# Projections of a four-layer cross-attention kernel: x turned tile by tile, units on four turn banks, value weights in two loads

## The chip, the cores and the metric

One core of one Trainium2 chip runs the whole kernel as one launch. The metric is the device time of that launch in microseconds, the median of several runs. TensorE (PE in the rows) multiplies and transposes into PSUM, which has eight banks of 128 x 512 float32. ScalarE (ACT), VectorE (DVE) and GpSimd (POOL) move and reshape data between PSUM and SBUF, and SyncE (SP) issues most of the DMAs. The engines run side by side and meet only at semaphores.

## The reference, cut to what matters

Four gated layers, each a cross-attention and a feed-forward part, act on x (2 x 256 rows of 512) with a context of 2 x 512 rows. Two of the eight parts matter here: the first attention (layer 0) and the last one (layer 3). Both project keys and values from the context; the last also from x itself.

```python
# layer 0: query = layernorm(x); key = value = ctx; rope on queries and keys
q = (query @ wq).reshape(bs, sq, 32, 128).transpose(0, 2, 1, 3)
k = (key @ wk).reshape(bs, sk, 8, 1, 128)      # repeated 4 times over the heads
v = (value @ wv).reshape(bs, sk, 8, 1, 128)
q, k = _apply_rope(q, 0), _apply_rope(k, 0)
attn = softmax(q @ k^T / sqrt(128) + mask)
out = (attn @ v).reshape(bs, sq, 32 * 128) @ wo
...
# layer 3: latents = layernorm(x)
kv = jnp.concatenate([context, latents], axis=1)
q = rms_norm(heads(latents @ Wq), q_norm_w)
k = rms_norm(heads(kv @ Wk), k_norm_w)
v = heads(kv @ Wv)
out = softmax(q @ k^T / sqrt(128)) @ v @ Wo
```

After each part x = x + tanh(gate) * part.

## The kernel before

Every float32 operand of a product is split into two float16 parts, high and low (`pair`), and `three` (lines 648 to 653) issues three matmuls for one product: high x high, high x low, low x high. ScalarE makes the high part by copying, and VectorE or GpSimd makes the low part by subtracting.

`pe_project` and its partners `act_project`, `dve_project` and `pool_project` run twice: for the first attention (`A0`, memory `M0`) and the last (`A3`, memory `M3`). Each engine has its own instruction stream, in the order in which it is written.

- **Key tiles.** The context is eight tiles of 128 rows (`NX` = 8, the first four are batch 0, `NC` = 4). For a tile n, TensorE makes two key products of 12 matmuls (banks 0 and 1) and two value products of 12 (banks 2 and 3), and turns each half of the keys by four transposes into bank 4 or 5 (`BANK_T`, line 703 in the rows). Between product and turn the keys are rotated by VectorE and summed by GpSimd (A0, `dve_rope` and line 1446), or scaled: squares on ScalarE, the root on GpSimd, the product on VectorE (A3). ScalarE and VectorE then write the high and low parts of values and keys (lines 1182 and 1184, 1708 and 1712). The last attention has four more tiles, 8 to 11, made from x (`xT`).
- **Turns.** `pe_turn` transposes a tile of ctx or x (four transposes, line 672) into a bank given by `turn_bank`; `act_turned` (line 1133) and `dve_turned` (line 1617) write the high and low parts of the turned tile into `ctxT` or `xT`. A turn waits until the turn before the last is emptied. In the first attention the four ctx tiles of batch 1 are turned one behind each of tiles 0 to 3, in banks 6 and 7. The normed x (`xn`, from `dve_normed`) is turned in one group, `pe_norm`, ahead of tile 6, in banks 4 and 5.
- **Order on the engines.** `SPANS` (line 150) cuts the tiles in 0 to 2, 3 to 5 and 6 to 7. Behind the first span ScalarE and GpSimd split the query weights, behind the second the output weights (`convert`, lines 1173 and 1440). TensorE waits for all turned ctx ahead of tile 4 (lines 741 and 742), and for the last low part of tile 5 ahead of the turns of x (line 745).
- **Units.** A unit u is the query product of one row tile of x with one group of weights (bank u), followed by the same rotation or scaling and one turn into bank 4 or 5. The four units of the first group stand at the end of `pe_project`; all rotations and low parts of the tiles are waited for first (lines 759 and 760). The attention proper follows, with its own units interleaved.
- **Weights.** `load_attention` issues key and value weights on SP's queue. In the first attention the key weights come as two halves, the value weights as one load of 2 MB (line 530), and the four quarters of the value weights are rounded by ScalarE (line 1160); GpSimd takes the low parts of quarters 0 and 2 (line 1417) and VectorE those of 1 and 3 (`dve_value_weights`, line 1691), ahead of the first rotation.

Of the kernel before, what the change touches and what calls it, by code (L numbers as in the profile page):

```python
# [27 lines left out]
P = 128  # L28
D = 512
NC = D // P  # L30
# [3 lines left out]
NT = B * SQ // P  # L34
# [144 lines left out]
def build(nc, T, out):  # L179
    root = ExitStack()  # L180
    with root:
# [67 lines left out]
        ld_k2 = sem("ld_k2")  # L249
        const_ready = sem("const_ready")  # L250
# [269 lines left out]
        def load_attention(sp, a, m, w, after, afterwards=lambda: None, later=lambda: None):  # L520
# [3 lines left out]
            for x in range(2):  # L524
                halves = w["kv"[x]].rearrange("(c p) n -> p c n", p=P)
                if a is A0 and x == 0:
                    sp.dma_start(m.stage_kv[0][:, 0:2], halves[:, 0:2]).then_inc(s.ld_k, 16)
                    sp.dma_start(m.stage_kv[0][:, 2:4], halves[:, 2:4]).then_inc(ld_k2, 16)
                else:
                    sp.dma_start(m.stage_kv[x], halves).then_inc((s.ld_k, s.ld_v)[x], 16)  # L530
# [129 lines left out]
        def turn_bank(n):  # L660

            return (BANK_O if NC <= n < NX else BANK_T) + n % 2
# [25 lines left out]
        def pe_project(pe, a, m):  # L688
# [46 lines left out]
            if a is A0:  # L735
# [5 lines left out]
                pe.wait_ge(xt_hi, NX)  # L741
                pe.wait_ge(xt_lo, NX)
            with pe.Fori(NC if a is A0 else 1, SPANS[2][0]) as t:
                tile(ctxT, t, t, False)
            pe.wait_ge(s.kv_lo, 4 * SPANS[2][0])
            pe_norm(pe, a.sub, m.xn)
            norm_parts(pe, a.sub, NT - 1)
            with pe.Fori(SPANS[2][0], NX) as t:
                tile(ctxT, t, t, False)
            tiles = NX  # L750
            if a is A3:
                with pe.Fori(0, NT) as t:
# [6 lines left out]
            pe.wait_ge(s.kv_pre, 2 * tiles)  # L759
            pe.wait_ge(s.kv_lo, 4 * tiles)  # L760
            for u in range(NT + 2):
                if u < NT:
                    product(u, tok_cols(xT, u), m.wq, 0).then_inc(s.un_mm, 1)
                v = u - 2
                if v >= 0:
                    pe.wait_ge(unit_ready, v + 1)
                    if v >= 2:
                        pe.wait_ge(s.un_lo, v - 1)
                    turn(BANK_T + v % 2, work[0], v % 2).then_inc(s.un_tp, 1)
# [381 lines left out]
        def act_kv_weights(act, m, which=(0, 1)):  # L1151

            s = m.s
            for x in which:
                loaded, done = ((s.ld_k, s.cv_khi), (s.ld_v, s.cv_vhi))[x]
                act.wait_ge(loaded, 16)
                for c in range(NC):
                    if m is M0 and x == 0 and c == 2:
                        act.wait_ge(ld_k2, 16)
                    act.activation(m.wkv[x][0][:, c, :], m.stage_kv[x][:, c, :], ACT.Copy).then_inc(done, 1)  # L1160

        def act_project(act, a, m):
# [24 lines left out]
            for start, end, then in SPANS:  # L1187
                if then is None:
                    act_norm(act, a.sub)
                first = start  # L1190
                if a is A0 and start < NC:
                    first = min(end, NC)
                    for n in range(start, first):
                        tile(n)
                        act_turned(act, NC + n, ctxT, (NC + n) * P)
                if first < end:
# [948 lines left out]
```

## Time and profile before

| | |
|---|---|
| median of 3 runs | 1481.6 us (1475.63 to 1482.57) |
| the profiled execution | 1486.68 us, of which its span is 1484.8 us |
| TensorE matmuls | 1325.2 us busy, 89% of the span |
| VectorE | 1055.5 us, 71% |
| ScalarE | 699.7 us, 47% |
| GpSimd | 692.3 us, 47% |
| mean granted TensorE clock | 0.951 |

The first attention's tiles and units run from 17.8 us to about 149 us of the span, the last one's from 824 us to about 990 us. Busy time of TensorE counts a matmul longer when its clock is at the lower level, so a high share can hold lost time.

### The profile page before, as it was taken

Reading aid. Unit: us, or ns where it says so; the run is one execution under the profiler, and the core shown is the slowest. Engines: PE = TensorE matmul, PEld = TensorE weight load, DVE = VectorE, ACT = ScalarE, POOL = GpSimd, SP = SyncE. Lnnn points to the kernel's source line nnn. Section 1 sums busy time; section 2 is a strip of 40 time slices with the busy share of each in tenths; the row PEclk is TensorE's granted clock in tenths of the full one; section 3 lists DMA queues with packets and bytes.
Section 4 is the critical chain, followed back from the end, with each engine's and each line's share of the span. In section 5 each row is a group of like instructions: output and inputs, shape, how many; then the busy total and the mean of one; then the engine's idle time right before and its main releaser. Section 6 shows DMA issues by size and latency. Waiting matters only on the chain.

```text
span 1484.8 us, 22937 instructions
## 1 busy us (share of the span) xinstructions
PE 1325.2 (89%) x7050; PEld 681.3 (46%) x7050; DVE 1055.5 (71%) x1999; ACT 699.7 (47%) x1702; POOL 692.3 (47%) x701
## 2 busy tenths in 40 slices
PE   5988899999999756768888998979999999999988
PEld 2444344444444323436655444434455545445454
DVE  5634888889889686768867433348887887888855
ACT  3221444545444232457778344445555555555432
POOL 2322657667665260113324432236665665665531
PEclk9989899999999976779999999989999999999989
DMA  7000577666676430500002000008877767766950
GB/s 271 29 29 0 107 149 136 133 151 143 131 156 114 82 107 5 222 1 2 1 2 113 29 28 29 0 17 183 151 137 173 154 134 174 145 146 133 178 100 29
DMA packets 380047, 149.31 MB, mean 101 GB/s; under 512 B 352153, under 2 KB 353817, under 8 KB 379474
## 3 DMA queue, kind: packets, MB, share of 16 engines
q1 hardware_dynamic: 378498, 147.96, 44.7%
q10 hardware_dynamic: 1488, 0.59, 0.2%
q8 instruction: 32, 0.52, 0.1%
q14 instruction: 29, 0.24, 0.1%
HBM read 63.58 MB, written 1.05 MB: 44 GB/s over the span
## 4 chain that ended last, share of the span: by engine, by line
PE 66%; DVE 13%; issue 8%; ACT 5%; DMA 4%; POOL 3%; SPq 1%; DVEq 0%; ACTq 0%; POOLq 0%
PE PS L651 13%; PE PS L652 13%; PE PS L653 13%; PE PS L864 9%; PE PS L879 6%; DVE arena L1812 3%; PE PS L885 2%; DVE arena L1796 2%; PE PS L828 1%; PE PS L703 1%; POOL arena L1494 1%; PE PS L919 1%; PE PS L997 1%; DMA arena<-x_wv 1%; PE PS L816 1%
## 5 line engine op out<-in xcount | busy, mean ns | idle before, releaser
L651 PE MATMUL PS<-arena 128*128 128x512 f16 (+6 forms) x1164 | 434.0, 374 | 54.8 <-POOL arena L1417 12.5
L652 PE MATMUL PS<-arena 128*128 128x512 f16 (+6 forms) x1164 | 433.7, 374 | 0.0
L653 PE MATMUL PS<-arena 128*128 128x512 f16 (+6 forms) x1164 | 432.4, 373 | 0.0
L1494 POOL TENSOR_SCALAR arena<-arena 128x512 f16<-128x512 f32 (+1 forms) x256 | 280.2, 1095 | 179.2 <-DVE arena L1805 175.6
L1812 DVE SCALAR_TENSOR_TENSOR arena<-arena 128x512 f16<-128x512 f32 (+1 forms) x256 | 272.3, 1064 | 13.8 <-POOL arena L1494 13.1
L864 PE MATMUL PS<-arena 128*128 128x512 f16 x960 | 237.0, 379 | 5.2 <-DMA arena<-arena 5.0
L1264 ACT ACTIVATE arena<-PS,arena 128x768 f32<-128x768 f32 (+1 forms) x192 | 159.1, 828 | 167.7 <-DVE arena L1796 104.2
L1417 POOL TENSOR_TENSOR arena<-arena 128x512 f16<-128x512 f32 (+3 forms) x157 | 194.9, 1253 | 69.2 <-ACT arena L1160 38.4
L651 PEld LDWEIGHTS PS<-arena 128*128 128x128 f16 (+3 forms) x1164 | 117.1, 101 | 192.3 <-issue 59.0
L1796 DVE TENSOR_REDUCE arena<-PS 128x1 f32<-128x768 f32 (+1 forms) x192 | 165.1, 861 | 47.3 <-PE PS L653 46.4
L653 PEld LDWEIGHTS PS<-arena 128*128 128x128 f16 (+3 forms) x1164 | 117.1, 101 | 128.1 <-issue 14.2
L652 PEld LDWEIGHTS PS<-arena 128*128 128x128 f16 (+3 forms) x1164 | 116.8, 100 | 124.2 <-issue 11.6
L1264 ACT ACTIVATE arena<-arena 128x512 f32<-128x512 f32 x128 | 92.2, 720 | 144.9 <-DVE arena L1793 144.6
L864 PEld LDWEIGHTS PS<-arena 128*128 (+1 forms) x960 | 93.3, 98 | 97.5 <-issue 10.1
L879 PE MATMUL PS<-arena 128*128 (+1 forms) x512 | 122.2, 382 | 12.5 <-ACT arena L1251 11.0
L1675 DVE TENSOR_TENSOR arena<-PS,arena 128x512 f32<-128x512 f32 x56 | 38.4, 686 | 76.8 <-POOL arena L1423 76.8
L1143 ACT ACTIVATE arena<-PS 128x128 f32<-128x128 f32 x224 | 58.7, 278 | 67.2 <-PE PS L653 57.9
L1793 DVE CUSTOM_DVE_ANT_0 arena<-PS,arena 128x512 f32<-128x512 f32 x128 | 87.4, 684 | 2.6 <-issue 1.7
L1421 POOL TENSOR_TENSOR arena<-arena 128x4 f32<-128x4 f32 x56 | 11.4, 204 | 161.0 <-ACT arena L1143 161.0
L1473 POOL TENSOR_TENSOR arena<-arena 128x512 f32<-128x512 f32 x32 | 54.1, 1690 | 62.3 <-DVE arena L1670 62.3
L879 PEld LDWEIGHTS PS<-arena 128*128 128x128 f16 x512 | 48.4, 98 | 73.1 <-ACT arena L1251 19.2
L1182 ACT ACTIVATE arena<-PS 128x512 f32 (+1 forms) x40 | 23.9, 597 | 118.7 <-PE PS L653 118.7
(196 smaller groups left out, 1742.9 us busy)
## 6 DMA issues: line engine op xcount, KB each, us to landing
arena<-x_wq SPq DMA_DIRECT2D x16, 1024.0 KB, 6.0
arena<-x_wo SPq DMA_DIRECT2D x16, 1024.0 KB, 6.4
arena<-x_wv SPq DMA_DIRECT2D x2, 2048.0 KB, 14.8
arena<-arena SPq DMA_TRANSPOSE x256, 3.7
arena<-f_up SPq DMA_DIRECT2D x1, 4096.0 KB, 13.7
arena<-f_down SPq DMA_DIRECT2D x1, 4096.0 KB, 24.6
arena<-ctx SPq DMA_DIRECT2D x2, 1024.0 KB, 12.8
arena<-x_wk SPq DMA_DIRECT2D x2, 1024.0 KB, 10.0
```

The lines of the kernel that those rows point to most:

```text
L651: pe.matmul(ps, lh, rh, start=first, stop=False)
L652: pe.matmul(ps, lh, rl, start=False, stop=False)
L653: return pe.matmul(ps, ll, rh, start=False, stop=last)
L864: last = pe.matmul(PS[:, BANK_O, :], m.V[step == 2][:, tile_of(b, c), bass.ds(j * P, P)], PT[step == 3][:, c, :], start=step == 1 and c == ...
L879: pe.matmul(PS[:, BANK_Y, :], m.O[0][:, h, :], m.wo[x][:, par + h, :], start=h + x == 0, stop=False)
L1143: last = act.activation(work[1][:, ring, h * P:(h + 1) * P], PS[:, bank, h * P:(h + 1) * P], ACT.Square, scale=float(P) ** -0.5, accum_out ...
L1264: act.activation(dst, src, ACT.Exp, bias=peak[:, k % 4:k % 4 + 1], scale=scale, accum_out=sum_).then_inc(s.exped, 1)
L1417: return pool.tensor_tensor(dst, src, hi, ALU.subtract)
L1494: pool.tensor_scalar(m.split[:, h, 0, :], s.prob[:, prob_ring(a, k), :], inv[:, k % 4:k % 4 + 1], 1.0, ALU.mult, ALU.mult).then_inc(s.prob ...
L1793: dve.tensor_tensor_reduce(s.prob[:, k % 4, :], PS[:, bank, :], negmask[:, k // HG, :], 1.0, BIG, ALU.add, ALU.min, peak[:, k % 4:k % 4 + ...
L1796: dve.tensor_reduce(peak[:, k % 4:k % 4 + 1], PSflat[:, bank * 512:bank * 512 + a.keys], AX.X, ALU.max, negate=True).then_inc(s.peaked, 1)
L1812: dve.scalar_tensor_tensor(out=m.split[:, k % 4, 1, :], in0=s.prob[:, prob_ring(a, k), :], scalar=inv[:, k % 4:k % 4 + 1], in1=m.split[:, ...
```

## The change

Four things change, all in the two projections.

- The value weights of the first attention come as two loads of two quarters each, the second with a semaphore of its own (`ld_v2`), as the key weights already do.
- The turns of x no longer stand in one group ahead of tile 6: one stands behind each of tiles 4 to 7 on TensorE, and their copies on ScalarE and VectorE behind the same tile there. They use banks 6 and 7. VectorE makes the normed x one row tile at a time, behind tiles 3 to 6. The wait for all turned ctx ahead of tile 4 becomes a wait per tile. The last attention waits for all of x behind tile 7.
- The units' turns use banks 4 to 7, one each, and the wait ahead of all units becomes a wait per bank, placed at the product or turn that needs the bank.
- Loops over tiles are partly written out.

```diff
--- before.py
+++ after.py
@@ -247,6 +247,7 @@
         ld_x = sem("ld_x")
         ld_ctx = [sem("ld_ctx%d" % b) for b in range(B)]
         ld_k2 = sem("ld_k2")
+        ld_v2 = sem("ld_v2")
         const_ready = sem("const_ready")
         gate_ready = sem("gate_ready")
         dve_chain = sem("dve_chain")
@@ -523,9 +524,9 @@
             after()
             for x in range(2):
                 halves = w["kv"[x]].rearrange("(c p) n -> p c n", p=P)
-                if a is A0 and x == 0:
-                    sp.dma_start(m.stage_kv[0][:, 0:2], halves[:, 0:2]).then_inc(s.ld_k, 16)
-                    sp.dma_start(m.stage_kv[0][:, 2:4], halves[:, 2:4]).then_inc(ld_k2, 16)
+                if a is A0:
+                    sp.dma_start(m.stage_kv[x][:, 0:2], halves[:, 0:2]).then_inc((s.ld_k, s.ld_v)[x], 16)
+                    sp.dma_start(m.stage_kv[x][:, 2:4], halves[:, 2:4]).then_inc((ld_k2, ld_v2)[x], 16)
                 else:
                     sp.dma_start(m.stage_kv[x], halves).then_inc((s.ld_k, s.ld_v)[x], 16)
             afterwards()
@@ -659,7 +660,8 @@
 
         def turn_bank(n):
 
-            return (BANK_O if NC <= n < NX else BANK_T) + n % 2
+            spare = NC <= n < NX + NT or NX + NT * A3.sub <= n < NX + NT * A3.sub + NT
+            return (BANK_O if spare else BANK_T) + n % 2
 
         def pe_turn(pe, n, src, ready):
 
@@ -738,17 +740,18 @@
                     pe_turn(pe, NC + t - 1, ctx_nat[1][:, t - 1, :], lambda: None)
                     tile(ctxT, t, t, False)
                 pe_turn(pe, NX - 1, ctx_nat[1][:, NC - 1, :], lambda: None)
-                pe.wait_ge(xt_hi, NX)
-                pe.wait_ge(xt_lo, NX)
-            with pe.Fori(NC if a is A0 else 1, SPANS[2][0]) as t:
-                tile(ctxT, t, t, False)
-            pe.wait_ge(s.kv_lo, 4 * SPANS[2][0])
-            pe_norm(pe, a.sub, m.xn)
-            norm_parts(pe, a.sub, NT - 1)
-            with pe.Fori(SPANS[2][0], NX) as t:
-                tile(ctxT, t, t, False)
+            else:
+                with pe.Fori(1, NC) as t:
+                    tile(ctxT, t, t, False)
+            for t in range(NT):
+                if a is A0:
+                    pe.wait_ge(xt_hi, NC + t + 1)
+                    pe.wait_ge(xt_lo, NC + t + 1)
+                tile(ctxT, NC + t, NC + t, False)
+                pe_turn(pe, NX + NT * a.sub + t, m.xn[t], lambda: pe.wait_ge(xn_ready, NT * a.sub + t + 1))
             tiles = NX
             if a is A3:
+                norm_parts(pe, a.sub, NT - 1)
                 with pe.Fori(0, NT) as t:
                     tile(xT, t, t + NX, False)
                 tiles += NT
@@ -756,17 +759,23 @@
             pe.wait_ge(s.cv_hi, 4)
             pe.wait_ge(s.cv_lo, 4)
             unit_ready = s.un_tok if a is A0 else s.un_pre
-            pe.wait_ge(s.kv_pre, 2 * tiles)
-            pe.wait_ge(s.kv_lo, 4 * tiles)
             for u in range(NT + 2):
                 if u < NT:
+                    if a is A0:
+                        norm_parts(pe, a.sub, u)
+                    if u < 2:
+                        pe.wait_ge(s.kv_pre, 2 * tiles - 1 + u)
+                    else:
+                        pe.wait_ge(s.kv_lo, 4 * tiles - 3 + 2 * (u - 2))
                     product(u, tok_cols(xT, u), m.wq, 0).then_inc(s.un_mm, 1)
                 v = u - 2
                 if v >= 0:
                     pe.wait_ge(unit_ready, v + 1)
-                    if v >= 2:
-                        pe.wait_ge(s.un_lo, v - 1)
-                    turn(BANK_T + v % 2, work[0], v % 2).then_inc(s.un_tp, 1)
+                    if v < 2:
+                        pe.wait_ge(s.kv_lo, 4 * tiles - 2 + 2 * v)
+                    else:
+                        norm_parts(pe, a.sub, NT - 1)
+                    turn(BANK_T + v, work[0], v % 2).then_inc(s.un_tp, 1)
 
         def scores_bank(a, k):
             return k % 4 if a.ring == 4 else 2 * (k % 2)
@@ -1155,8 +1164,8 @@
                 loaded, done = ((s.ld_k, s.cv_khi), (s.ld_v, s.cv_vhi))[x]
                 act.wait_ge(loaded, 16)
                 for c in range(NC):
-                    if m is M0 and x == 0 and c == 2:
-                        act.wait_ge(ld_k2, 16)
+                    if m is M0 and c == 2:
+                        act.wait_ge((ld_k2, ld_v2)[x], 16)
                     act.activation(m.wkv[x][0][:, c, :], m.stage_kv[x][:, c, :], ACT.Copy).then_inc(done, 1)
 
         def act_project(act, a, m):
@@ -1184,20 +1193,23 @@
                     act.activation(m.K[0][:, k * HG:(k + 1) * HG, bass.ds(n * P, P)], heads(PS[:, BANK_T + k, :]),
                                    ACT.Identity, scale=qcol[:, 1:2]).then_inc(s.kv_hi, 1)
 
-            for start, end, then in SPANS:
-                if then is None:
-                    act_norm(act, a.sub)
-                first = start
-                if a is A0 and start < NC:
-                    first = min(end, NC)
-                    for n in range(start, first):
-                        tile(n)
+            def tiles(start, end):
+                for n in range(start, end):
+                    tile(n)
+                    if a is A0 and n < NC:
                         act_turned(act, NC + n, ctxT, (NC + n) * P)
-                if first < end:
-                    with act.Fori(first, end) as n:
-                        tile(n)
-                if then is not None:
-                    convert(then)
+                    if n >= NC:
+                        act_turned(act, NX + NT * a.sub + n - NC, xT, (n - NC) * P)
+
+            if a is A0:
+                tiles(0, 3)
+            else:
+                with act.Fori(0, 3) as n:
+                    tile(n)
+            convert(0)
+            tiles(3, 6)
+            convert(1)
+            tiles(6, NX)
             if a is A3:
                 with act.Fori(NX, NX + NT) as n:
                     tile(n)
@@ -1207,7 +1219,7 @@
                     act_squares(act, u, u % 2, s.un_sq)
                 if u:
                     act.wait_ge(s.un_tp, u)
-                    act.activation(m.Q[0][:, :, (u - 1) * P:u * P], heads(PS[:, BANK_T + (u - 1) % 2, :]),
+                    act.activation(m.Q[0][:, :, (u - 1) * P:u * P], heads(PS[:, BANK_T + u - 1, :]),
                                    ACT.Identity, scale=qcol[:, 0:1]).then_inc(s.un_hi, 1)
 
         def act_convert(act, m, i, n, units):
@@ -1716,23 +1728,25 @@
 
             if a is A0:
                 dve_value_weights(dve, m)
-                for n in range(NC):
+                first = 0
+            else:
+                with dve.Fori(0, 3) as n:
                     tile(n)
+                first = 3
+            for n in range(first, NX):
+                tile(n)
+                if a is A0 and n < NC:
                     dve_turned(dve, NC + n, ctxT, (NC + n) * P)
-                    if n == 1:
-                        dve.wait_ge(ld_x, 16)
-                        dve_variance(dve, 0)
-                    if n == 2:
-                        dve.wait_ge(ln_rstd, 1)
-            dve.wait_ge(s.cv_vlo, NC)
-            for t in range(NT):
-                dve_normed(dve, m.xn[t], t)
-            with dve.Fori(NC if a is A0 else 0, SPANS[2][0]) as n:
-                tile(n)
-            for t in range(NT):
-                dve_turned(dve, NX + NT * a.sub + t, xT, t * P)
-            with dve.Fori(SPANS[2][0], NX) as n:
-                tile(n)
+                if n >= NC:
+                    dve_turned(dve, NX + NT * a.sub + n - NC, xT, (n - NC) * P)
+                if a is A0 and n == 1:
+                    dve.wait_ge(ld_x, 16)
+                    dve_variance(dve, 0)
+                if n == 3:
+                    dve.wait_ge(s.cv_vlo, NC)
+                    dve.wait_ge(ln_rstd, a.sub + 1)
+                if 3 <= n < NX - 1:
+                    dve_normed(dve, m.xn[n - 3], n - 3)
             if a is A3:
                 with dve.Fori(NX, NX + NT) as n:
                     tile(n)
@@ -1740,7 +1754,7 @@
                 if u < NT:
                     dve_unit(dve, a, m, u, u, u)
                 if u:
-                    dve_unit_lo(dve, m, u - 1, u - 1, BANK_T + (u - 1) % 2)
+                    dve_unit_lo(dve, m, u - 1, u - 1, BANK_T + u - 1)
 
         def dve_unit(dve, a, m, U, u, bank):
             if a is A0:
```

## Rows read from the trace of the kernel before

**Rows 1.** By stretch: width, busy us (instructions) per engine, clock, DMA share, GB/s.

```profile
24.81:34.83 10.02, 7.88 (x33) 4.01 (x33) 6.11 (x9) 1.52 (x3) 3.59 (x3) 0.83 0.61 214
35.27:46.93 11.66, 11.66 (x62) 6.08 (x60) 5.99 (x12) 2.82 (x6) 2.53 (x2) 1.00 0.00 0
70.27:76.32 6.05, 3.81 (x11) 1.32 (x10) 3.74 (x7) 1.00 (x2) 0.00 (x0) 0.72 0.00 0
96.84:110.41 13.57, 8.59 (x32) 4.37 (x30) 4.02 (x6) 5.28 (x10) 4.50 (x4) 0.62 0.25 79
130.06:132.20 2.14, 0.17 (x2) 0.03 (x1) 1.35 (x2) 1.04 (x2) 0.00 (x0) 1.00 0.00 0
893.64:905.65 12.01, 6.77 (x30) 3.31 (x29) 3.93 (x6) 5.38 (x10) 4.50 (x4) 0.86 0.26 89
970.46:977.51 7.05, 5.08 (x17) 1.93 (x16) 1.35 (x2) 1.82 (x9) 0.00 (x0) 0.76 0.01 2
...
105.02:110.41 5.39, 5.39 (x14) 1.94 (x14) 0.00 (x0) 0.00 (x0) 0.00 (x0) 0.51 0.45 166
```

**Rows 2.** Instructions in order, TensorE, end of tile 2: start, duration, engine, line, count.

```profile
57.74 0.60 PE L703 MATMUL PS<-arena 128*128 128x128 f32 x4
58.17 0.60 PE L672 MATMUL PS<-arena 128*128 128x128 f32 x4
```

**Rows 3.** Instructions in order, SP's queue: the issues of the weight loads.

```profile
1.25 0.50 SPq L527 DMA_DIRECT2D arena<-x_wk  x1
...
1.79 0.47 SPq L528 DMA_DIRECT2D arena<-x_wk  x1
...
2.30 1.23 SPq L530 DMA_DIRECT2D arena<-x_wv  x1
```

**Rows 4.** DMA issues at 1.25, 1.79, 2.30: KB, us to landing.

```profile
arena<-x_wk SPq DMA_DIRECT2D x1, 1024.0 KB, 8.7
...
arena<-x_wk SPq DMA_DIRECT2D x1, 1024.0 KB, 11.2
...
arena<-x_wv SPq DMA_DIRECT2D x1, 2048.0 KB, 17.1
```

**Rows 5.** Instructions in order, weight parts of the first attention: [idle before <- releaser].

```profile
11.95 3.88 ACT L1160 ACTIVATE arena<-arena 128x1024 f16<-128x1024 f32 x4
13.04 4.63 DVE L1683 TENSOR_TENSOR arena<-arena 128x1024 f16<-128x1024 f32 x4 [0.26 <-ACT arena L1160]
...
19.48 3.90 ACT L1160 ACTIVATE arena<-arena 128x1024 f16<-128x1024 f32 x4 [3.64 <-DMA arena<-x_wv]
...
21.59 5.37 DVE L1691 TENSOR_TENSOR arena<-arena 128x1024 f16<-128x1024 f32 x2 [3.92 <-ACT arena L1160]
```

**Rows 6.** TensorE's waits, 15 to 170 us: total, times, longest.

```profile
PE PS L651 <- DVE arena L1617: 4.1, 2, 2.2
...
PE PS L651 <- DVE arena L1691: 2.1, 1, 2.1
```

**Rows 7.** Instructions in order: first rotation and GpSimd's sums of tile 0.

```profile
26.88 0.68 DVE L1666 TENSOR_TENSOR arena<-PS,arena 128x512 f32<-128x512 f32 x1
...
28.30 2.52 POOL L1446 TENSOR_TENSOR arena<-arena 128x512 f32<-128x512 f32 x2 [2.42 <-DVE arena L1670]
```

**Rows 8.** Instructions in order: tile 3 of the first attention.

```profile
64.66 2.50 POOL L1446 TENSOR_TENSOR arena<-arena 128x512 f32<-128x512 f32 x2
...
66.38 0.60 PE L703 MATMUL PS<-arena 128*128 128x128 f32 x4
```

**Rows 9.** Instructions in order, TensorE: turn of unit 2, first attention.

```profile
144.73 0.66 PE L703 MATMUL PS<-arena 128*128 128x128 f32 x4 [1.14 <-POOL arena L1473]
```

**Rows 10.** TensorE's instructions: tile 3 of the last attention, first turn.

```profile
867.66 0.65 PE L703 MATMUL PS<-arena 128*128 128x128 f32 x4 [0.29 <-DVE arena L1675]
```

**Rows 11.** Instructions: issue of the next query weights, wait for splits.

```profile
103.00 0.37 SPq L541 DMA_DIRECT2D arena<-x_wq  x1
...
162.01 0.59 PE L651 MATMUL PS<-arena 128*128 128x512 f16 x1 [7.23 <-POOL arena L1417]
```

## The prediction

> **What bounds the kernel now.** I read the views in this order: the page (TensorE is busy most of the span and the chain that ended last runs mainly over its products), then TensorE's waits in the stretches of the two projections, since only `pe_project` and its partners change, then those stretches instruction by instruction, and last a table by stretch that prices each gap. Outside the projections nothing changes; there the question is only whether a gain is kept.
>
> The reader is to see two things in the table by stretch [rows 1]. A tile with one turn behind it runs without a gap in 11.66 us at full clock. Two groups of four transposes stand 0.43 us apart [rows 2], so a transpose takes 0.108 and, with 48 products and 12 transposes in the tile, a product (11.66 - 1.30) / 48 = 0.216. The other six stretches are longer than their work. What each loses is its width less its work at that pace (the counts in the rows hold one to three instructions that ran over from before). A stretch loses twice: the engine stands still, and then the granted clock is at its lower level (1.2 instead of 2.4 GHz, a share below 1.00 in PEclk) until work has gone on for a while. I price both together.
>
> **The change part by part.** All times are of the profiled execution.
>
> (a) Value weights as two loads, first attention. Today one load is issued at 2.30 and takes 17.1, so it lands at 19.4; ScalarE then rounds its four quarters, GpSimd and VectorE take the low parts of two each, and VectorE ends at 21.59 + 5.37 = 26.96 [rows 3 to 5]. TensorE has finished the key products by 24.81 and waits for VectorE [rows 6], then runs cold. The stretch from 24.81 to 34.83 holds 24 products and 8 transposes, 6.05 us of work; it loses 3.97. The two key halves landed at 1.25 + 8.7 = 9.95 and 1.79 + 11.2 = 12.99 [rows 3, 4], one behind the other, 3.0 apart; half of the 6.4 from 12.99 to 19.4 puts the first value half at 16.2. ScalarE is free at 11.95 + 3.88 = 15.83 [rows 5]: quarters 0 and 1 become ready at 17.2 and 18.2, quarters 2 and 3, behind the second half at 19.4, at 20.5 and 21.4. VectorE's second quarter then starts at 21.6 and, at the 2.69 it takes beside a busy GpSimd (5.37 / 2), ends at 24.3: 0.5 before TensorE asks. The first rotation follows (26.88 to GpSimd's start at 28.30 is 1.42, then 1.26 for GpSimd's sum [rows 7]): 24.3 + 1.42 + 1.26 = 27.0, and TensorE wants it after 12 products at 24.81 + 2.59 = 27.4. So the whole 3.97 goes. If the first half did not come early nothing is gained: 0 to 4.0, and I take 4.0, as the key halves are the nearest row. GpSimd's first value quarter now starts at about 17.4, beside VectorE's last key quarter, which ends at 17.67; VectorE's slowdown from 1.16 to 2.69 over the remaining 0.3 would delay TensorE by up to 0.4. Inside the range. The extra issue on SP costs nothing: a 1 MB issue takes 0.5 and the 2 MB one took 1.23 [rows 3], so ctx and x behind it are not later.
>
> The Trainium skill (DMA: Bandwidth & Descriptors, "Anatomy of one DMA") gives each load, measured on loads that GpSimd issues, a fixed cost of about 2.0 us, mostly waiting for confirmation; taken in series here, an estimate by that page, the second half would land near 21.4 and the whole sum would be some 3 us smaller. The key halves, 3.0 apart for 1 MB, show no such addition; the rival below has the price from rows.
>
> (b) The wait for all of ctx before tile 4 becomes one per turn, and turn 4 was made three tiles earlier. Gone: 70.27 to 76.32, 6.05 less 9 products (1.94) = 4.1.
>
> (c) The four turns of x between tiles 5 and 6, first attention. The wait for the last low part, for xn and for ScalarE and VectorE turn by turn goes; the 16 transposes (1.73) stay, behind tiles 4 to 7. 96.84 to 110.41 is 13.57 less 1.73 and 13 products (2.81) = 9.0. Are the turns free of waits in their new places? Turn t stands behind tile 4 + t on TensorE and needs xn of t, which VectorE makes behind tile 3 + t, a whole tile (over 11 us) earlier; VectorE is busy 5.99 us of such a tile [rows 1], and one pass of this width, at most 0.7, is added to it. ScalarE and VectorE empty each bank behind their tile, in spare banks 6 and 7 that tiles do not use. GpSimd's output-weight splits now fall under tile 6, as the query-weight splits fall under tile 3 today: there GpSimd makes the two sums from 64.66 to 67.16 and TensorE turns the first at 66.38 without a wait [rows 8], 0.5 after it was ready. Nothing, or up to 0.5.
>
> (d) Units of the first attention start right behind turn 3: their banks ask only for the last tile's rotations and value parts, long done, not for its last key low part. 2.1 gone (130.06 to 132.20, which holds no work). The two further turn banks are worth nothing: turn 2 waits for GpSimd's sum [rows 9], and the bank was free before that.
>
> (e) Same as (c), last attention: 893.64 to 905.65, 12.01 less 1.73 and 12 products (2.59) = 7.7.
>
> (f) New in the last attention: behind tile 7 stands turn 3 and at once a wait for all turned x, since the next tiles read it. Queued behind that wait are all products of the four x tiles. This is the wait of (b), a turn asked for right after it is issued, behind ScalarE's and VectorE's work on the tile; TensorE idled 2.2 there [rows 6] and lost 4.1 with the cold products. Bounds: 2.2 if the clock holds, as it does through the idle of (d) (PEclk 1.00 in its row), 2.2 + 2.6 = 4.8 if it costs what it cost in (c), where 13 products took 5.39 (105.02 to 110.41 [rows 1]) instead of 2.81. I take 4.1 lost. The Trainium skill (TensorE: Matmul & The Clock Gate, "A second HAM failure mode") says that short idles between groups of matmuls, if frequent, make the clock fall and rise again and again; by that page the loss is the 4.1 and not the 2.2, and the trace has it both ways, a fall in (b) and none in the row of (d).
> The splits under tile 6 cost here what the same splits cost under tile 3, a wait of 0.3 [rows 10], a little more with the added copy on ScalarE: 0.4 lost, 0 to 1.
>
> (g) Units of the last attention: 970.46 to 977.51, 7.05 less 15 products (3.24) = 3.8 gone, by the reason of (d).
>
> **Sum.** 4.0 + 4.1 + 9.0 + 2.1 = 19.2 in the first attention and 7.7 - 4.1 - 0.4 + 3.8 = 7.0 in the last, 26.2 together. What follows each projection moves along: the long wait at 162.01, 7.23 for GpSimd's splits of the next query weights, hangs on ScalarE's and GpSimd's work inside the attention, and their load was issued at 103.00 [rows 11], 50 us before, so that it does not stand still while the rest moves. The profiled execution took 1486.7 us (span 1484.8 and 1.9 around it); 1486.7 - 26.2 = 1460.5. The median of the runs shown is 5.1 lower, 1481.6, so I predict 1481.6 - 26.2 = 1455.4.
>
> **The rivals.**
> 1. The value halves bring nothing. If both halves are served together, or the second pays an extra cost, VectorE is late again. It decides once the second half is more than 0.5 late; at 2.7 late (0.5 and the 2.15 from 24.81 to 26.96) all of (a) is lost. Against it: the key halves came one by one. Time 1455.4 + 4.0 = 1459.4.
> 2. The turns wait in their new places: xn, GpSimd's splits or a bank late at the turns of tiles 4 to 7, with the clock falling after each. At four of the eight turns, the 4.1 of (b) each, 16.4 lost: 1471.8. Against it: the room shown in (c).
> 3. The first attention's gain is swallowed: its start waits for something that does not move, and only the 7.0 of the last remain: 1474.6, within 0.5%. It would take the query weights landing 40 us late; against it [rows 11].
> 4. The other side: slower. One mechanism, the turn behind each of tiles 4 to 7 stopping TensorE, in both attentions, because VectorE reaches xn of t only behind the tile that TensorE has just finished. Eight stops of an idle w and 1.9 cold (4.1 less 2.2): the gain of 26.2 is used up at w = 1.4; at w = 3.0 the time is 1455.4 + 8 x 4.9 = 1494.6. That needs VectorE about 10 us later than (c) has it.
>
> **How the numbers follow.** My forecast 0.72 (its own range 1451 to 1460, from (f) without cold products, 1453.5, to (a) at half and up to 1 lost under tile 6, and 2 for the scatter of runs either way); rival 1 0.14; rival 2 0.07; rival 3 0.03; rival 4 0.02; the rest, 0.02, a gain larger than the gaps counted. The range holds the forecast and rival 1 with the scatter of the runs before, whose lowest is 6.0 under their median (1453.5 - 6.0 = 1447.5, so 1448), and ends above at 1467, where (a) is lost, (f) costs its upper 4.8, tile 6 costs 1 and the runs lie 6 high: 1455.4 + 4.0 + 0.7 + 0.6 + 6 = 1466.7. Half a per cent, 7 us, is about what a measurement of this kernel can tell from no change. Faster by more: forecast, rivals 1 and 2 and the rest, 0.95; I give 0.94. Same: rival 3 and a little, 0.04. Slower 0.02.
>
> **What the changed profile would show.** Right: the first value products of the first attention start with no idle near 24.8 and PEclk stays 1.00 to the end of the tiles; the first unit product stands 0.43 behind the last turn of tile 7; TensorE's span from first key product to the last unit turn is 19 us shorter in the first projection and 7 in the last; exactly one new wait, about 2.2, ahead of the first x tile of the last attention. Wrong: idle ahead of the value products (rival 1), ahead of turns of x (2, 4), or a wait behind the first projection that has grown by its gain (3). The prediction fails most easily in (c), the largest term, if ScalarE or GpSimd is late under tile 6, and in (f), whose clock is not in my hands.

## The result, and the profile after

| | before | after |
|---|---|---|
| median of 4 runs each, us | 1482.09 (1475.63 to 1483.71) | 1459.34 (1457.58 to 1462.27) |
| ratio of the medians, 95% interval | | 0.985 (0.9828 to 0.9872) |
| profiled execution, us (span, mean granted clock) | 1486.68 (1484.8, 0.951) | 1458.37 (1456.4, 0.957) |

The change is faster by 22.8 us at the medians; 1455.4 was predicted, with a range of 1448 to 1467. The two profiled executions stand 28.3 apart, more than the sum of 26.2.

Two words are used throughout. Cold products are those issued 0.43 us apart, as at the lower clock level, instead of 0.216. A wait is the figure that the profile prints; the idle time counts from when the next product would have started at full pace and is some 0.15 to 0.2 longer.

TensorE's waits in the first projection, after (total, times, longest):

```profile
PE PS L652 <- DVE arena L1695: 6.4, 1, 6.4
PE PS L652 <- POOL arena L1429: 6.2, 1, 6.2
PE PS L705 <- POOL arena L1485: 3.5, 2, 2.4
```

The same view of before (15 to 170 us) has eight lines. Two are [rows 6]; three more are the wait ahead of the units (the first below) and two of those in the group of turns, which also holds one of the two waits on L1617 in [rows 6]:

```profile
PE PS L651 <- DVE arena L1712: 2.0, 1, 2.0
PE PS L672 <- DVE arena L1712: 1.9, 1, 1.9
PE PS L672 <- ACT arena L1133: 1.3, 1, 1.3
```

The other three are left after: the start on the first key weights, the units' turns on GpSimd's sums, and the start of the attention. The waits for the value weights, for all of ctx, for the group of turns and ahead of the units are gone. In the last projection the same group's lines are gone too, and one wait stands in a new place, the last line here:

```profile
PE PS L705 <- DVE arena L1687: 4.8, 5, 2.4
PE PS L652 <- ACT arena L1276: 4.5, 5, 1.7
...
PE PS L652 <- DVE arena L1629: 2.2, 1, 2.2
```

Instructions in order, after: start, duration, engine, line, and in brackets the idle time before.

```profile
15.83 2.00 ACT L1169 ACTIVATE arena<-arena 128x1024 f16<-128x1024 f32 x2 [0.25 <-DMA arena<-x_wv]
17.04 2.36 POOL L1429 TENSOR_TENSOR arena<-arena 128x1024 f16<-128x1024 f32 x1 [16.00 <-ACT arena L1169]
17.94 2.53 DVE L1703 TENSOR_TENSOR arena<-arena 128x1024 f16<-128x1024 f32 x1 [0.53 <-ACT arena L1169]
19.50 2.00 ACT L1169 ACTIVATE arena<-arena 128x1024 f16<-128x1024 f32 x2 [1.66 <-DMA arena<-x_wv]
20.63 2.13 POOL L1429 TENSOR_TENSOR arena<-arena 128x1024 f16<-128x1024 f32 x1 [1.24 <-ACT arena L1169]
21.53 2.31 DVE L1703 TENSOR_TENSOR arena<-arena 128x1024 f16<-128x1024 f32 x1 [1.06 <-ACT arena L1169]
...
27.34 0.60 PE L705 MATMUL PS<-arena 128*128 128x128 f32 x4
...
112.50 0.60 PE L674 MATMUL PS<-arena 128*128 128x128 f32 x4
112.93 0.38 PE L652 MATMUL PS<-arena 128*128 128x512 f16 x1
...
128.49 1.12 PE L705 MATMUL PS<-arena 128*128 128x128 f32 x4 [2.36 <-POOL arena L1485]
...
142.76 0.58 PE L652 MATMUL PS<-arena 128*128 128x512 f16 x1 [6.24 <-POOL arena L1429]
...
882.70 0.66 PE L705 MATMUL PS<-arena 128*128 128x128 f32 x4 [0.35 <-DVE arena L1687]
...
897.88 0.60 PE L674 MATMUL PS<-arena 128*128 128x128 f32 x4
...
899.54 0.68 DVE L1629 TENSOR_TENSOR arena<-PS,arena 128x512 f16<-128x512 f32 x1
...
900.73 0.39 PE L652 MATMUL PS<-arena 128*128 128x512 f16 x1 [2.24 <-DVE arena L1629]
```

The reader is to see four things. The value quarters that VectorE makes end at 21.53 + 2.31 = 23.84, where they ended at 26.96 before [rows 5], and ahead of TensorE's first value product at 24.75. The first turn of a rotation follows at 27.34 without idle time. The first unit product stands 0.43 behind the last turn of x (112.50, 112.93). In the last attention the first x tile starts at 900.73, 2.24 late, and the first turn of a rotation in tile 6 (882.70) is 0.35 late.

By stretch, each projection from its first product on, the first to its last unit turn and the last to behind its second (width, then busy us and instructions of PE, PEld, DVE, ACT, POOL, granted clock, DMA share, GB/s). Before:

```profile
17.81:147.80 129.99, 115.16 (x541) 57.24 (x541) 65.54 (x118) 33.21 (x56) 40.42 (x31) 0.93 0.14 49
824.35:986.50 162.15, 152.66 (x745) 75.43 (x743) 60.11 (x96) 66.65 (x280) 42.80 (x64) 0.98 0.06 20
```

After:

```profile
17.56:128.50 110.94, 107.44 (x541) 55.02 (x541) 65.18 (x118) 31.26 (x55) 39.31 (x31) 1.00 0.17 59
804.51:957.00 152.49, 148.70 (x745) 74.60 (x743) 59.66 (x94) 65.64 (x277) 42.70 (x64) 1.00 0.07 21
898.32:904.32 6.00, 3.76 (x19) 1.68 (x18) 1.90 (x3) 1.78 (x9) 0.00 (x0) 1.00 0.00 0
```

TensorE issues the same 541 and 745 instructions; the idle time goes, and the granted clock (a share of 2.4 GHz) is 1.00 over both projections, also in the six microseconds around the new wait. Two cold stretches remain at their edges. The first ten products of the first projection are still 0.43 apart; the trace has no clock record for them, so the row's 1.00 does not show it. And behind the wait of 2.36 ahead of the last unit turn of the first projection the clock still falls:

```profile
128.50:134.50 6.00, 6.00 (x17) 2.73 (x18) 3.84 (x11) 2.17 (x5) 0.37 (x1) 0.52 0.00 0
```

There 12 cold products follow, and 6 in before; they run into the wait for the start of the attention, which is shorter by about as much (6.24 and 7.23).

To the last unit turn, at 147.75 and 989.57 before and 128.49 and 960.97 after, the first projection went from 129.94 to 110.93 and the last from 165.22 to 156.46: 19.0 and 8.8 shorter, where 19.2 and 7.0 were predicted.

### The profile page after: what moved, and what is told of

Same layout as the page of the kernel before. It is cut to its first block, busy times and chain, and to the rows that moved or that the text cites. A ratio compares the mean times of both kernels' runs of the same rounds, so it can differ in the third digit from the quotient of the medians.

```text
span 1456.4 us, 22585 instructions
## 1 busy us (share of the span) xinstructions
PE 1314.6 (90%) x7050; PEld 677.6 (47%) x7050; DVE 1055.7 (72%) x1999; ACT 698.7 (48%) x1702; POOL 690.7 (47%) x701
## 4 chain that ended last, share of the span: by engine, by line
PE 68%; DVE 13%; issue 8%; ACT 4%; POOL 4%; DMA 3%; SPq 1%; DVEq 0%; ACTq 0%; POOLq 0%
PE PS L652 13%; PE PS L654 13%; PE PS L653 13%; PE PS L873 10%; PE PS L888 7%; DVE arena L1826 2%; PE PS L894 2%; DVE arena L1810 2%; PE PS L837 2%; POOL arena L1506 2%; PE PS L705 1%; PE PS L674 1%; POOL arena L1429 1%; PE PS L928 1%; PE PS L1006 1%
## 5 line engine op out<-in xcount | busy, mean ns | idle before, releaser
L1191 ACT ACTIVATE arena<-PS 128x512 f16<-128x512 f32 (+1 forms) x40 | 23.9, 597 | 104.8 <-PE PS L654 104.8
```

## The experiments

All times are medians in us; a ratio is to the kernel before on the same chip, with its 95% interval. The length of a projection is that from its first product to its last unit turn.

Part of the first projection's length has nothing to do with the edits. Its first 24 products need 5.2 at full pace; from the first to where the 25th is due it was 7.2, 7.5 and 7.6 in the three profiles of after, 7.0 and 8.1 in the two of before, and 6.8 to 8.1 in the others. What is over 5.2 is called the cold start here. Without it the first projection of after is 108.9 in all three profiles, and that of before 128.1 and 125.4.

**Both kernels again.** No edit.

> The kernel before, unchanged, timed and profiled once more. My theory of the shortfall (22.7 us at the median where the two profiled executions are 28.3 apart): the gaps cost idle time, which is the same in each execution, and cold products behind them, which are not. Expected: the six stretches again idle 2.1, 2.4, 6.5, 2.1, 6.0 and 2.1 within 0.3 each, but the cold loss behind them, 9.5 us in the first profile, comes out different, below 7, and the execution is shorter than 1486.7 by about as much. Rival: the profiled execution was long for a reason elsewhere, outside the projections; then the cold loss is again 9 to 10 and the time differs all the same.

> The changed kernel, unchanged, timed once more beside many runs of the kernel before. My theory: the first comparison had two low ones among its four runs of before; with more runs of both the difference of the medians is 24 to 26 us, ratio 0.983 to 0.984, close to the 26.2 that was summed. Rival: the change is really worth 22, because the cold products and the late value load that the sum took from one profile are smaller on average: ratio 0.985 again.

> The changed kernel, unchanged, as the yardstick for the three kernels beside it on the same chip: ratio to before 0.983 to 0.985, median 1457 to 1460.

Before again: 1484.37, ratio 1.0006 (0.9985 to 1.0026). After again: 1458.24, 0.9835 (0.9819 to 0.9851); a third time 1461.13, 0.9867 (0.9847 to 0.9888). The gain is 20.5 to 24.2 over three comparisons; the first repeat of after came out as expected, the second slower than the 1457 to 1460 expected. The projections of after repeat (111.25 and 156.43; 111.30 and 156.43), the first one of before does not: 128.32 instead of 129.94 (165.71 in the last). TensorE's waits of before again:

```profile
PE PS L651 <- DVE arena L1617: 4.0, 2, 2.2
PE PS L651 <- DVE arena L1691: 0.7, 1, 0.7
```

The wait for the value weights was 0.7, not 2.1 [rows 6], and nothing behind it ran cold. Cold products stood behind the other five gaps, 1.7, 1.3, 1.7, 1.9 and 1.7, about 8 together and not below 7, as was expected; the third of them, ahead of the units of the first attention, had none in the first profile. So before pays for its gaps by a different amount each time. Its times scatter with the granted clock: among its runs are 0.949 at 1488.0 and 0.959 at 1474.8.

**The value halves alone, and all but the halves.** One kernel is before with this edit, the other is after with it undone.

```diff
+        ld_v2 = sem("ld_v2")
...
-                if a is A0 and x == 0:
-                    sp.dma_start(m.stage_kv[0][:, 0:2], halves[:, 0:2]).then_inc(s.ld_k, 16)
-                    sp.dma_start(m.stage_kv[0][:, 2:4], halves[:, 2:4]).then_inc(ld_k2, 16)
+                if a is A0:
+                    sp.dma_start(m.stage_kv[x][:, 0:2], halves[:, 0:2]).then_inc((s.ld_k, s.ld_v)[x], 16)
+                    sp.dma_start(m.stage_kv[x][:, 2:4], halves[:, 2:4]).then_inc((ld_k2, ld_v2)[x], 16)
...
-                    if m is M0 and x == 0 and c == 2:
-                        act.wait_ge(ld_k2, 16)
+                    if m is M0 and c == 2:
+                        act.wait_ge((ld_k2, ld_v2)[x], 16)
```

> Only the value weights as two loads, all else as before. My theory: the 2.1 us wait ahead of the first value products goes, and the cold products behind it: 2.1 to 4.0 us faster, ratio 0.997 to 0.9985. Rival: a gain in the first tile is given back at the next gap (the wait for all of ctx ahead of tile 4 grows by it): ratio 1.000, and the wait ahead of tile 4 longer than 2.2.

> The changed kernel with the value weights as one load again. My theory: the wait of 2.1 us ahead of the first value products and up to 2 of cold products come back, nothing else: 18 to 21 us faster than before, ratio 0.986 to 0.988, against 0.985 of the whole change. Rival: the halves are worth more together with the other edits than alone (the sum of both single gains differs from the whole by over 2 us).

Halves alone: 1480.61 beside 1483.43 and 1484.37 of before on the same chip, 0.9986 (0.9966 to 1.0006): 2.8 to 3.8 at the medians, with an interval that includes no change. Its first projection is 126.29, and the wait line for the value weights is gone. That is 3.65 shorter than the first profile's and 2.0 shorter than that of before again; of the 2.0 only 0.9 is the idle time of the value wait, the rest is a cold start shorter by 1.1 and a different amount of cold products at other gaps. All but the halves: 1460.15, 0.9853 (0.9827 to 0.9879), a little faster than the 0.986 to 0.988 expected; its median is 0.8 above that of after's first four runs, on another chip. Its first projection is 112.68, or 110.6 without its cold start: 1.7 longer than after, with the wait back:

```profile
PE PS L651 <- DVE arena L1702: 1.5, 1, 1.5
```

The halves remove the wait each time. What it costs is a wait of 0.7 to 2.1, with cold products behind it in one profile of three. Rival 1 (no gain) falls by the profiles, not by the medians; the size of 4.0 was the upper end.

**The wait for ctx undone.** In after, the first attention waits for all turned ctx ahead of tile 4 again.

```diff
-                    pe.wait_ge(xt_hi, NC + t + 1)
-                    pe.wait_ge(xt_lo, NC + t + 1)
+                    pe.wait_ge(xt_hi, NX)
+                    pe.wait_ge(xt_lo, NX)
```

> The changed kernel with the wait for all of the turned context ahead of tile 4 put back, in the first attention. My theory: 2.4 us of idle ahead of tile 4 come back, and 0 to 1.7 of cold products, and nothing behind it makes up for them: 2.4 to 4.1 slower than the changed kernel. Rival: the engines that empty the banks catch up meanwhile and later waits shrink: under 1 us slower.

1460.0, 0.9851 (0.9834 to 0.9869): 1.8 slower than after (1458.24), less than the 2.4 to 4.1 expected. The first projection is 112.59, or 110.9 without its cold start, 2.0 longer. Instructions in order around the wait:

```profile
65.71 0.60 PE L674 MATMUL PS<-arena 128*128 128x128 f32 x4
68.16 0.38 PE L652 MATMUL PS<-arena 128*128 128x512 f16 x1 [1.84 <-issue]
```

and the stretch around it, columns as above:

```profile
66.10:72.00 5.90, 4.06 (x20) 1.79 (x19) 3.46 (x7) 1.04 (x2) 0.00 (x0) 1.00 0.00 1
```

The wait is back and TensorE idles 2.0 (from 66.14, 0.43 behind the turn, to 68.16), but the clock stays at 2.4 GHz. In before again the same place has the fall:

```profile
68.30:74.40 6.10, 3.88 (x13) 1.44 (x12) 3.74 (x7) 1.00 (x2) 0.00 (x0) 0.77 0.00 0
```

**The wait ahead of the units undone.**

```diff
+            pe.wait_ge(s.kv_pre, 2 * tiles)
+            pe.wait_ge(s.kv_lo, 4 * tiles)
             for u in range(NT + 2):
```

> The changed kernel with the wait for all rotations and low parts ahead of all units put back, in both attentions. My theory: 1.7 us idle in the first (2.1 less the turn of x that now stands there) and 2.1 in the last come back, 3.8 in all, and with cold products up to 7: 3.8 to 7 slower than the changed kernel. Rival: the units' end hangs on the rotations and sums and not on TensorE's start, so that later waits at the unit turns shrink by it: under 1 us slower.

1460.85, 0.9853 (0.9835 to 0.9871): 2.6 slower than after, less than the 3.8 to 7 expected. The profile has 113.42 and 158.70: 1.6 longer in the first, without the cold starts, and 2.3 in the last. The wait of the first attention, then that of the last:

```profile
PE PS L652 <- issue: 1.5, 1, 1.5
...
PE PS L652 <- DVE arena L1726: 2.1, 1, 2.1
```

Both are idle time alone; the cold products of step (g) do not come back.

**The turns made to stop TensorE (rival 4).** In after, each turn of x waits for the low parts of the tile just finished.

```diff
+                pe.wait_ge(s.kv_lo, 4 * (NC + t + 1))
                 pe_turn(pe, NX + NT * a.sub + t, m.xn[t], lambda: pe.wait_ge(xn_ready, NT * a.sub + t + 1))
```

> The changed kernel with a stop ahead of each of the eight turns of x: the turn waits for the low parts of the tile that TensorE has just finished. It measures what a turn that waits would have cost. My theory: 2.0 us of idle at each, 16 in all, and the clock falls behind some of them only, up to 1.7 each: 16 to 26 slower than the changed kernel, and not slower than before. Rival: eight short idles so close together make the clock fall behind every one: 29 or more slower.

1474.81, 0.9947 (0.9932 to 0.9962): 16.6 slower than after, 7.6 faster than before. The projections are 119.12 and 165.79, 7.9 and 9.4 longer than after again's. TensorE's waits of the last projection:

```profile
PE PS L674 <- DVE arena L1725: 6.5, 4, 1.6
PE PS L652 <- DVE arena L1630: 1.8, 1, 1.8
```

The stretch of the four stops in the first, columns as above:

```profile
75.00:135.00 60.00, 51.88 (x265) 26.65 (x263) 30.07 (x54) 15.64 (x27) 16.31 (x14) 1.00 0.06 18
```

Four stops in 60 us, each a wait of 1.6 and an idle time of 1.8, leave the granted clock at 1.00; the wait of 1.8 ahead of x, right behind the last of the second four, does have cold products, 2.5 lost. So eight stops in the new places cost 16.6 and would still not have made the kernel slower than before. The changed kernel has none of them, and rivals 2 and 4 fall.

The Trainium skill (TensorE: Matmul & The Clock Gate, "A second HAM failure mode") has frequent short idles between groups of matmuls make the clock fall and rise. The trace agrees for the stops of before (0.72 [rows 1]), and not for these eight idles of 1.8, which stand some 13.5 us apart.

**The turns of x back in a group.** Before with the halves, the per-tile waits for ctx, the per-bank waits and four banks of the units; only the turns of x stay ahead of tile 6.

```diff
-                pe.wait_ge(xt_hi, NX)
-                pe.wait_ge(xt_lo, NX)
+                for t in range(NC, SPANS[2][0]):
+                    pe.wait_ge(xt_hi, t + 1)
+                    pe.wait_ge(xt_lo, t + 1)
+                    tile(ctxT, t, t, False)
...
-            pe.wait_ge(s.kv_pre, 2 * tiles)
-            pe.wait_ge(s.kv_lo, 4 * tiles)
             for u in range(NT + 2):
                 if u < NT:
+                    if u < 2:
+                        pe.wait_ge(s.kv_pre, 2 * tiles - 1 + u)
+                    else:
+                        pe.wait_ge(s.kv_lo, 4 * tiles - 3 + 2 * (u - 2))
```

> All of the change except its largest part: the four turns of x stand again in one group ahead of tile 6 in both attentions. My theory: against the changed kernel the idle of the two groups comes back (6.5 and 6.0 us less the turns, which stay), the 2.4 ahead of the x tiles and the 0.35 under tile 6 go, and up to 4.3 of cold products come: 10 to 14 slower than the changed kernel, so 10 to 14 faster than before. Rival: the parts overlap (a gap closed early only moves work into the next one); then this kernel is within 5 of the changed one.

1470.32, 0.9932 (0.9913 to 0.9951): 9.2 slower than after (1461.13), a little less than the 10 to 14 expected. Its projections are 118.54 and 161.87, 7.24 and 5.44 longer (7.9 in the first, without the cold starts). TensorE's waits in the last, with the group's three lines back:

```profile
PE PS L673 <- DVE arena L1718: 2.0, 1, 2.0
PE PS L652 <- DVE arena L1623: 1.8, 1, 1.8
PE PS L673 <- ACT arena L1139: 1.3, 1, 1.3
```

The move of these turns is the largest part of the change: 13.3 by the profile, 9.2 at the medians. It is net of the wait ahead of the x tiles that the move brings.

Undone one by one, the parts come to 21 in the profiles (halves 1.7, ctx wait 2.0, unit waits 3.9, turns 13.3), where both projections together went down by 28.0. The rest is for the most part cold products that stood behind the gaps of before and did not come back when a gap was put into the changed kernel.

**Two turn banks for the units, as before.**

```diff
-                        norm_parts(pe, a.sub, NT - 1)
-                    turn(BANK_T + v, work[0], v % 2).then_inc(s.un_tp, 1)
+                        pe.wait_ge(s.un_lo, v - 1)
+                    turn(BANK_T + v % 2, work[0], v % 2).then_inc(s.un_tp, 1)
```

Turns 2 and 3 wait for the copy out of their bank again, and ScalarE and VectorE read `BANK_T + (u - 1) % 2`.

> The changed kernel with the unit turns on two banks again, the third and fourth waiting for the low parts of the first and second. My theory: the third and fourth turn wait longer for GpSimd's sums (first attention) and for VectorE's scaling (last) than for a bank, so nothing changes: within 1 us of the changed kernel, and the waits ahead of these turns 1.1 and 2.4 as before. Rival: the bank was the wait: 2 to 4 us slower.

1460.05, 0.9863 (0.9842 to 0.9884), within 1.1 of after. Without its cold start the first projection is 108.9, as in after, and TensorE's waits at the units' turns are those of after, to the digit:

```profile
PE PS L705 <- POOL arena L1485: 3.5, 2, 2.4
```

The two further banks bring nothing.

**The wait ahead of the x tiles removed.** In after, the last attention waits for three of four turned x, runs its first x tile, and only then waits for the fourth and makes the last turn of the rotations.

```diff
-                norm_parts(pe, a.sub, NT - 1)
-                with pe.Fori(0, NT) as t:
+                norm_parts(pe, a.sub, NT - 2)
+                tile(xT, 0, NX, False)
+                norm_parts(pe, a.sub, NT - 1)
+                with pe.Fori(1, NT) as t:
```

> The changed kernel, but in the last attention tile 8 waits only for the turns of x up to the third one, and the wait for the fourth stands behind tile 8, 11 us later. My theory: the one wait of 2.2 us that the change added goes, without another in its place: 2.2 to 4 us faster than the changed kernel, ratio to before about 0.983. Rival: the wait is not for the turn but for the tile's own parts (keys and values of tile 7), and stands there in any case: same time as the changed kernel.

> The changed kernel with the last attention's wait for the fourth turn of x moved behind tile 8, as tried before, now beside kernels of the same chip. My theory: 2.4 us of idle less and no cold products saved, as none stood behind it: 2 to 3 us faster than the changed kernel, ratio to before 0.981 to 0.983. Rival: the 4 to 5 us of the first trial, which would need a gain outside of the wait.

1454.42, 0.9812 (0.9787 to 0.9837), and on another chip 1455.89, 0.9832 (0.9811 to 0.9852), beside 1461.13 for after. This version beats both kernels. TensorE's waits in its last projection:

```profile
PE PS L652 <- ACT arena L1278: 4.9, 5, 1.7
PE PS L705 <- DVE arena L1689: 4.8, 5, 2.4
```

The line with 2.2 is gone and the last projection is 154.04 in both profiles, 2.4 shorter than after's. On the chip that after shared the median is 5.2 better, where 2 to 3 were expected. The two profiled executions there are 3.1 apart: 2.4 for the wait and 0.8 for a shorter cold start (6.8 against 7.6). What is beyond that no stretch shows.

## Why the prediction was right, and where it was off

**(c), (e), the turns of x.** Borne out. Ahead of no turn behind tiles 4 to 7 does TensorE wait, and the group's stretches [rows 1] have no counterpart after. Putting the group back costs 13.3 in the profile, without the cold starts; 9.0 + 7.7 less the 2.4 of the wait that comes with the move, and 0.35 under tile 6, is 13.9.

**(d), (g), the units.** The start 0.43 behind the last turn is as forecast. The terms were 2.1 and 3.8; undone, the waits cost 1.6 and 2.3. In the first a turn of x, 0.43, now stands where TensorE idled. The 3.8 held 1.65 of cold products, which the changed kernel does not pay when the wait is put back. The extra banks are worth nothing, as said.

**(b), the wait for ctx.** The wait is gone, as forecast. Its price of 4.1 is what before pays, 2.4 idle and 1.65 cold, together the 4.1 [rows 1, 6]; put back into the changed kernel it is 2.0.

**(a), the value halves.** The mechanism is right: the halves landed at 2.31 + 13.5 = 15.8 and 3.32 + 16.2 = 19.5 (forecast 16.2 and 19.4), one behind the other; VectorE ended at 23.84 (forecast 24.3). DMA issues of after, KB and us to landing:

```profile
arena<-x_wv SPq DMA_DIRECT2D x1, 1024.0 KB, 13.5
arena<-x_wv SPq DMA_DIRECT2D x1, 1024.0 KB, 16.2
```

The size was off: the 4.0, 2.3 of it idle and 1.7 cold, came from the profile in which VectorE ended latest (26.96; 26.67 in before again and 26.37 with the halves undone), and the cold products behind it came in that profile alone. In before again a longer cold start also made TensorE ask 1.1 later. In those two profiles the wait cost 0.9 and 1.7, and at the medians the halves were worth 0.8 to 3.8. The Trainium skill (DMA: Bandwidth & Descriptors, "Anatomy of one DMA") gives a load a fixed cost of about 2.0, measured on loads that GpSimd issues. By an estimate from it, taken in series, the second half would have landed near 21.4; it landed at 19.5, so that cost does not add up in series here.

**(f), the new wait.** The place and the cause were right, a single wait of 2.24 ahead of the first x tile. The term was mis-sized: 4.1 taken, of which 2.2 idle and 1.9 cold. Three profiles of after have an idle time of 2.4 there and no cold product behind it, so the lower bound was the right end; that is most of why the last projection gained 8.8 and not 7.0. Tile 6's wait was 0.35 (0.4 taken).

**The swallowed gain (rival 3).** The start of the attention stands 14.27 behind the last unit turn after (142.76 - 128.49) and 14.26 before (162.01 [rows 11] - 147.75). Nothing was swallowed.

**The sum against the time.** Idle and cold of the gaps, worked out for the profiled pair, give 4.0 + 4.1 + 9.0 + 2.1 = 19.2 in the first projection, which is also what it lost without the cold starts (128.1 - 108.9), and 7.7 + 3.8 - 2.4 - 0.35 = 8.7 in the last: 27.9 of the 28.3 between the two executions. At the medians it is 20.5 to 24.2. The step that failed is the last one of the sum, subtracting from a median what was measured in one execution: the gaps of the first projection of before were dear in that execution, by 2.7 against before again.

That does not explain all of the shortfall. Against before again, the projections of after are 17.4 and 9.25 shorter, 26.6. The rest of the kernel, the time between the two projections and behind the last, was 1171.8 and 1170.4 in the two profiles of before and 1171.45, 1175.0 and 1171.85 in the three of after. Whether the 2 to 6 us between the 26.6 and the medians are lost there is left open: with one profile to a set of runs the scatter is as large.

The time alone does not tell the forecast from rival 1, either: 1459.34 lies at the upper end of the forecast's own range, 1451 to 1460, and on rival 1's 1459.4. What rules rival 1 out is that the value wait is gone in each profile with the halves.

## What to carry to other kernels

A gap of a few microseconds on the bounding engine is worth about its idle time, and the cold products behind it only perhaps: give the forecast both ends, and take a price from more than one execution before it is subtracted from a median. Four small transposes cost their 0.43 us when they stand behind a tile that covers the copies, and several times that in a group that every engine waits for. When a wait for a whole set is cut up, look for the last of the set: the one behind which the work is asked for at once keeps its wait, and moving one more independent tile ahead of it removed that too.

## What the runs showed of the hardware

The granted clock did not follow the length of an idle time alone, nor its place in the program. Waits of 2.2 ahead of tile 4 were followed by 1.7 us of cold products in before, in before again and with the halves alone. The wait of 2.36 at the last unit turn of the first attention was followed by them in before and in after (0.52 over six microseconds, in the row of the result section), and by none in the profile with the waits ahead of the units put back. The wait ahead of tile 4 put back into the changed kernel (1.84), that put back ahead of the units of the last attention (2.07), the one ahead of the x tiles (2.24) and the eight stops of 1.6 were followed by none. One wait of 1.97, ahead of the units of the first attention, went both ways in two executions of before. The rows are 6.5 us from the start of its idle time, first before, then before again:

```profile
130.06:136.56 6.50, 4.53 (x23) 2.03 (x22) 2.71 (x5) 1.04 (x2) 0.14 (x1) 1.00 0.00 0
126.80:133.30 6.50, 4.53 (x15) 1.71 (x14) 1.35 (x2) 1.04 (x2) 0.00 (x0) 0.74 0.00 0
```

What decides is not shown.

Two 1 MB halves on one queue took the same end as one load of 2 MB (19.5 and 19.4) but gave the first half at 15.8.

VectorE's value quarters took 2.53 and 2.31 beside GpSimd (2.69 in before), where its key quarters took 1.16 [rows 5], and GpSimd's took 2.36 and 2.13. VectorE's two ended 1.07 and 1.08 behind GpSimd's (20.47 behind 19.40, 23.84 behind 22.76), and the pair in before 1.09 behind. That is about one pass of VectorE by itself, as if it stood still until GpSimd's pass had ended; the runs do not test that reading.
